# Rotary halves exchanged by DMA, and gates of 20 experts spread by DMA

## The diff under test

Local layers: the heads' columns are laid out so that the two halves of a head lie on neighbouring partitions. Each projection is made once, with half the matmuls; the sine product is copied by two DMAs with a partition stride of two, which swap neighbours, and is then subtracted from the cosine product. Three of the eight sums move from GpSimd to VectorE. The clamp of the norms becomes a floor in the logarithm's bias and a minimum on the inverse. The split weights shrink from 5 to 3 column blocks a layer.

Experts: 12 experts are done as before. For the other 20, the gate rows go to DRAM once and come back two at a time as DMAs that broadcast them over the partitions; VectorE rectifies and gates straight from PSUM.

```diff
-def hidden_by(x):
-
-    return min(NE, AHEAD + 5 * (x + 1) // 7)
+HELD = (0, 1, 2, 3, 4, 7, 10, 13, 16, 19, 22, 25)
+DIRECT = tuple(x for x in range(NE) if x not in HELD)
+GATE_SLOTS = 4
+PAIRS_AHEAD_OF_WEIGHTS = 5
...
+                def widen_gates(pair):
+                    first, slot = DIRECT[2 * pair], pair % GATE_SLOTS
+                    if pair >= GATE_SLOTS:
+                        sp.wait_ge(gated, DIRECT[2 * (pair - GATE_SLOTS) + 1] + 1)
+                    sp.dma_start(wide_gates[slot], gate_rows[first:first + 2].partition_broadcast(P)).then_inc(wide_here[slot], 16)
...
+                c.local[0].load(sp, d)
+                sp.wait_ge(rows_ready, 1)
+                sp.dma_start(gate_rows, gate_rows_in[:]).then_inc(rows_written, 16)
+                sp.wait_ge(rows_written, 16)
+                for pair in range(PAIRS_AHEAD_OF_WEIGHTS):
+                    widen_gates(pair)
+                c.local[1].load(sp, d)
+                for pair in range(PAIRS_AHEAD_OF_WEIGHTS, len(DIRECT) // 2):
+                    widen_gates(pair)
                 c.local_consts.load(sp, d)
-                for layer in c.local:
-                    layer.load(sp, d)
...
+                    if x in HELD:
...
+                        nc.vector.tensor_tensor(hg[x % BEHIND][:], h[n][:], g_ps[n % 2], ALU.mult).then_inc(gated, 1)
+                    else:
...
+                        nc.vector.scalar_tensor_tensor(out=hg[x % BEHIND][:], in0=h_ps[n % len(H_BANKS)], scalar=0.0, in1=wide_gates[slot][:, n % 2],
+                                                       op0=ALU.max, op1=ALU.mult).then_inc(gated, 1)
...
-L_SPLIT = 5 * INNER
+L_SPLIT = 3 * INNER
-TH = 3
+TH = 4
+ADD_ON_VECTOR = (5, 6, 7)
...
+                    def exchange(i):
+                        sp.wait_ge(sines, 2 * NT * l + i + 1)
+                        if i >= TH:
+                            sp.wait_ge(*summed(l, i - TH))
...
+                        for n in range(2):
+                            sp.dma_start(exchanged[i % TH][n:P:2], th[i % TH][1 - n:P:2, 1]).then_inc(exchange_here[i % TH], 16)
...
-                        nc.gpsimd.tensor_tensor(tsum[mm % 2][:] if q else qf[:, mm], th[i % TH][:, 0], th[i % TH][:, 1],
-                                                ALU.add).then_inc(k_summed if q else q_summed, 1)
+                        pool.wait_ge(exchange_here[i % TH], n_exchanged(l, i))
+                        nc.gpsimd.tensor_tensor(tsum[mm % 2][:] if q else qf[:, mm], th[i % TH][:, 0], exchanged[i % TH][:],
+                                                ALU.subtract).then_inc(k_summed if q else q_summed, 1)
...
+                        nc.gpsimd.tensor_scalar(rinv[mm % 2][:], rinv[mm % 2][:], INVERSE_LIMIT, None, ALU.min).then_inc(k_limited, 1)
...
-                        for half in range(2):
-                            last = multiply(bank[2 * (i % 2) + half], w.columns(q, half, P * mm, P), hx_parts, parts)
+                        last = multiply(bank[i % TH], w.columns(q, P * mm, P), hx_parts, parts)
...
-                    for i in range(4):
+                    for i in range(7):
                         turn_halves(i)
...
+                    add_halves(5)
                     turn_halves(7)
...
+                    add_halves(6)
                     maxima(0)
-                    read_key_norm(3)
+                    add_halves(7)
                     maxima(1)
```

More of the change, by code:

```diff
@@ L965 @@
 LOW_ON_VECTOR = (3, 11, 19, 27, 29, 31)
-def hidden_by(x):
-    return min(NE, AHEAD + 5 * (x + 1) // 7)
-def new_hidden(x):
-    return range(hidden_by(x - 1), hidden_by(x))
+HELD = (0, 1, 2, 3, 4, 7, 10, 13, 16, 19, 22, 25)
+DIRECT = tuple(x for x in range(NE) if x not in HELD)
+DIRECT_LEAD = 2
+GATE_SLOTS = 4
+PAIRS_AHEAD_OF_WEIGHTS = 5
 def lows_before(x):
@@ L984 @@
 WARM_PRODUCTS = 2
-SPLIT_BESIDE = range(2, 2 + 3 * 10, 3)
+SPLIT_BESIDE = range(2, 2 + 5 * 6, 5)
 def phase_experts(c, d):
@@ L1005, in phase_experts @@
         x2_parts = ph.sb("x2_parts", [P, 2, T], F16)
-        h = [ph.sb(f"hidden{k}", [P, T]) for k in range(AHEAD + 2)]
+        h = [ph.sb(f"hidden{k}", [P, T]) for k in range(AHEAD)]
+        gate_rows_in, gate_rows = ph.sb("gate_rows_in", [NE, T]), nc.dram_tensor("gate_rows", (NE, T), F32, kind="Internal").ap()
+        wide_gates = [c.values[:, 2 * T * n:2 * T * n + 2 * T].rearrange("p (k t) -> p k t", k=2) for n in range(GATE_SLOTS)]
+        gate_rest_done, rows_ready, rows_written = (ph.sem(f"p3_{n}") for n in ("gate_rest", "gate_rows_ready", "gate_rows_written"))
+        wide_here = [ph.sem(f"p3_gates_wide{n}") for n in range(GATE_SLOTS)]
         hg = [ph.sb(f"hidden_gated{k}", [P, T]) for k in range(BEHIND)]
@@ L1046, in multiply, with hidden_held, hidden_direct, spread_gates @@
                     return nc.tensor.matmul(to, parts[:, 0, of], by[:, 0], start=False, stop=stop)
[L1048 to L1056, removed]
+                def hidden_held(n):
+                    x = HELD[n]
+                    if n >= len(H_BANKS):
+                        pe.wait_ge(rectified, n - len(H_BANKS) + 1)
+                    multiply(h_ps[n % len(H_BANKS)], c.key_parts, slice(P * x, P * x + P), x2_parts, True, True).then_inc(h_ready, 1)
+                def hidden_direct(n):
+                    x = DIRECT[n]
+                    if n >= len(H_BANKS):
+                        pe.wait_ge(gated, DIRECT[n - len(H_BANKS)] + 1)
+                    else:
+                        pe.wait_ge(rectified, AHEAD)
+                    multiply(h_ps[n % len(H_BANKS)], c.key_parts, slice(P * x, P * x + P), x2_parts, True, True).then_inc(h_ready, 1)
+                def spread_gates(n):
+                    if n >= 2:
+                        pe.wait_ge(gated, HELD[n - 2] + 1)
+                    nc.tensor.matmul(g_ps[n % 2], c.pick[:, HELD[n]], gate_parts[:], start=True, stop=True).then_inc(spread, 1)
                 def apply_values(x):
@@ L1078, in _ @@
                 pe.wait_ge(x2_low, 1)
-                for x in range(AHEAD // 2):
-                    hidden(x)
+                for n in range(AHEAD // 2):
+                    hidden_held(n)
                 pe.wait_ge(gate_ready, 1)
@@ L1084, in _ @@
                 last.then_inc(gate_turned, 1)
-                for x in range(AHEAD // 2, AHEAD):
-                    hidden(x)
+                for n in range(AHEAD // 2, AHEAD):
+                    hidden_held(n)
                 pe.wait_ge(gate_mid, 2)
@@ L1089, in _ @@
                 for x in range(NE + BEHIND):
[L1090 to L1093, removed]
+                    if x in HELD:
+                        spread_gates(HELD.index(x))
+                    if x + DIRECT_LEAD in DIRECT:
+                        hidden_direct(DIRECT.index(x + DIRECT_LEAD))
                     if x >= NE + BEHIND - 2:
-                        pe.wait_ge(rectified, NE)
+                        pe.wait_ge(gated, NE)
                         norm.keep_warm(x - NE - BEHIND + 3)
@@ L1120, in _ @@
                 nc.scalar.activation(e[:], logit_ps, ACT.Exp, scale=-1.0).then_inc(exped, 1)
-                for x in range(AHEAD):
-                    if x == AHEAD - 3:
+                for n in range(AHEAD):
+                    if n == AHEAD - 4:
+                        act.wait_ge(gate_rest_done, 1)
+                        nc.scalar.activation(gate_rows_in[:], gate_ps, ACT.Copy, scale=HIDDEN_SCALE / (WEIGHT_SCALE * X2_SCALE)).then_inc(rows_ready, 1)
+                    if n == AHEAD - 3:
                         act.wait_ge(gate_mid, 1)
                         nc.scalar.activation(gate_parts[NE:2 * NE, :], mid[:], ACT.Copy).then_inc(gate_mid, 1)
-                    rectify(x)
+                    rectify(n)
                 for x in range(NE):
-                    for n in new_hidden(x):
-                        rectify(n)
                     narrow(x)
@@ L1178, in _ @@
                 then(nc.vector.tensor_copy(gate_parts[0:NE, :], gate_ps))
-                then(nc.vector.tensor_tensor(rest[:], gate_ps, gate_parts[0:NE, :], ALU.subtract))
+                nc.vector.tensor_tensor(rest[:], gate_ps, gate_parts[0:NE, :], ALU.subtract).then_inc(gate_rest_done, 1)
+                dve.wait_ge(gate_rest_done, 1)
                 nc.vector.tensor_copy(mid[:], rest[:]).then_inc(gate_mid, 1)
@@ L1196, in _ @@
                                 dve.wait_ge(low, n)
-                    nc.vector.tensor_tensor(hg[x % BEHIND][:], h[x % (AHEAD + 2)][:], g_ps[x % 2], ALU.mult).then_inc(gated, 1)
+                    if x in HELD:
+                        n = HELD.index(x)
+                        dve.wait_ge(rectified, n + 1)
+                        dve.wait_ge(spread, n + 1)
+                        nc.vector.tensor_tensor(hg[x % BEHIND][:], h[n][:], g_ps[n % 2], ALU.mult).then_inc(gated, 1)
+                    else:
+                        n = DIRECT.index(x)
+                        slot = n // 2 % GATE_SLOTS
```

(142 more changed lines are left out.)

58 lines of the change are left out of this document (21 added, 37 removed).

## The computation

```python
# experts: top 4 of 32, gates by sigmoid
sel = sigmoid(x2 @ sel_w)
scores, idx = top_k(sel, 4)
gate = (one_hot(idx, 32) * scores[..., None]).sum(-2)
h = relu(einsum('bsd,edh->bseh', x2, keys))
moe_out = einsum('bseh,ehd,bse->bsd', h, values, gate)

# local layer, twice: 8 heads of 64
q, k, v = split(shift_token(x) @ wqkv, 3)
q = q / clip(norm(q), 1e-12) * q_scale        # k alike
rotate_half = lambda x: concatenate([-x[..., 32:], x[..., :32]])
q = q * cos * scale + rotate_half(q) * sin * scale
k = k * cos / scale + rotate_half(k) * sin / scale
o = local_attention(q * 8, k, v)              # window 64, softmax
x = x + o @ wo
```

## The kernel as it stood

| what | before |
|---|---|
| median time of three runs | 376.31 us |
| time of the profiled execution | 375.75 us |
| span of its slowest core | 374.0 us |
| PE busy | 345.4 us (92%) |
| DVE busy | 243.5 us (65%) |
| ACT busy | 216.7 us (58%) |
| POOL busy | 135.3 us (36%) |
| DMA moved | 21.22 MB |

### Profiler output for the unedited kernel

One profiled execution on the slowest core, in us unless ns is written; L12 is line 12 of the kernel. 1 busy time (PEld: TensorE's weight loads), 2 busy tenths in 40 slices (PEclk: granted clock), 3 DMA queues, 4 the chain that ended last, 5 costly groups with the idle time before them and its releaser, 6 DMA issues. The chain is left out here.

```text
span 374.0 us, 5960 instructions; the slowest of 8 cores (371.7 to 374.0 us)
## 1 busy us (share of the span) xinstructions
PE 345.4 (92%) x2130; PEld 172.6 (46%) x2130; DVE 243.5 (65%) x486; ACT 216.7 (58%) x482; POOL 135.3 (36%) x140
## 2 busy tenths in 40 slices
PE   4988779999999999899999899689999999999995
PEld 3554222332322324444444566355356765356763
DVE  0599886886576443577987337927668547867642
ACT  2751243563565775489887367423598472598463
POOL 5067535364200000018887102204865202855400
PEclk9999999999999999999999989999999999999999
DMA  7584990000000000795000000000130000120000
GB/s 173 164 217 119 322 283 10 1 0 3 0 2 0 3 0 0 221 305 197 2 0 2 2 1 0 2 0 2 28 73 3 2 0 0 30 60 12 5 0 28
DMA packets 8406, 21.22 MB, mean 57 GB/s; under 512 B 1420, under 2 KB 5004, under 8 KB 7596
## 3 DMA queue, kind: packets, MB, share of 16 engines
q1 hardware_dynamic: 8232, 20.70, 19.4%
q10 hardware_dynamic: 144, 0.13, 0.1%
HBM read 16.76 MB, written 2.88 MB: 53 GB/s over the span
## 5 line engine op out<-in xcount | busy, mean ns | idle before, releaser
L792 ACT ACTIVATE probs<-psum 128x512 f32<-128x512 f32 x64 | 37.6, 596 | 39.6 <-PE psum L612 34.7
L882 DVE TENSOR_REDUCE row_max<-psum 128x1 f32<-128x512 f32 x64 | 40.9, 684 | 11.8 <-PE psum L592 11.5
L1037 POOL TENSOR_TENSOR hidden_parts<-hidden_gated,hidden_parts 128x512 f16<-128x512 f32 x26 | 32.3, 1260 | 23.5 <-ACT hidden_parts L1114 23.5
L2093 ACT ACTIVATE l_probs<-psum,l_negmax,l_rq 128x128 f32<-128x128 f32 x64 | 28.4, 458 | 5.5 <-DVE l_negmax L2191 5.5
L503 POOL TENSOR_TENSOR rot<-turned_halves 128x512 f32<-128x512 f32 x16 | 20.4, 1300 | 16.6 <-DVE turned_halves L876 16.6
L1197 DVE TENSOR_TENSOR hidden_gated<-hidden,psum 128x512 f32<-128x512 f32 x32 | 21.2, 683 | 6.1 <-PE psum L1056 4.8
L1788 POOL TENSOR_TENSOR l_probs<-l_probs,l_prob_inverse 128x256 f32<-128x256 f32 x32 | 19.0, 614 | 16.5 <-DVE l_prob_inverse L2196 16.5
L509 POOL TENSOR_TENSOR rot_lo<-rot,rot_hi 128x512 f16<-128x512 f32 x16 | 18.4, 1159 | 18.2 <-ACT rot_hi L785 18.2
L610 PE MATMUL psum<-rot_hi,angle_hi 128*128 128x512 f16 x64 | 24.6, 385 | 0.0
L611 PE MATMUL psum<-rot_lo,angle_hi 128*128 128x512 f16 x64 | 24.3, 379 | 0.0
L612 PE MATMUL psum<-rot_hi,angle_lo 128*128 128x512 f16 x64 | 24.3, 379 | 0.0
(11 more groups left out here) (347 smaller groups left out, 833.1 us busy)
## 6 DMA issues: line engine op xcount, KB each, us to landing
l_weights<-in_l_weights SPq DMA_DIRECT2D x2, 2075.5 KB, 17.9
keys<-in_keys SPq DMA_DIRECT2D x1, 2048.0 KB, 12.6
values<-in_values SPq DMA_DIRECT2D x1, 2048.0 KB, 18.8
values<-values SPq DMA_DIRECT2D x14, 128.0 KB, 2.3
l_consts<-in_l_consts SPq DMA_DIRECT2D x1, 1104.0 KB, 7.7
ss_weights<-in_ss_weights SPq DMA_DIRECT2D x1, 949.0 KB, 5.4
q_slots<-values SPq DMA_DIRECT2D x6, 128.0 KB, 4.1
k_slots<-values SPq DMA_DIRECT2D x6, 128.0 KB, 4.2
```

Source lines behind the costliest of these rows:

```text
L792: nc.scalar.activation(probs[(4 * t + j) % 3][:, 2 * pair + rr], score_banks(t, j, pair)[rr], ACT.Exp, scale=SCALE).then_inc(exped, 1)
L882: nc.vector.tensor_reduce(row_max[:, k, pair, rr:rr + 1], rough_banks(u, k)[rr], AX_X, ALU.max).then_inc(maxed, 1)
L1037: nc.gpsimd.tensor_tensor(hg_parts[x % (BEHIND + 1)][:, 1], hg[x % BEHIND][:], hg_parts[x % (BEHIND + 1)][:, 0], ALU.subtract).then_inc(po ...
L2093: last = nc.scalar.activation(probs[u % 2][:, slot], score[u % 2][n][:, P * e:P * e + P], ACT.Exp, bias=negmax[u % 2][:, slot:slot + 1], s ...
```

## A guess before measuring

It took TensorE to bound the expert loop, with GpSimd nearly full after, and the chain to keys 0 and 1 to bound the local layers' first scores. 376.3 - 3 - 7.6 = 365.7 us; predicted 365.5, range 360.5 to 371.5.

## Measured

New time over old: 1.0104, so slower.

The changed kernel takes 379.68 us, the median of four runs (378.95 to 382.07), against 376.32 us for the kernel before (375.42 to 376.71). The ratio is 1.0104, 95% interval 1.0067 to 1.0142. The forecast was 365.5 us.

A forecast was written before the change was run, and what follows sets the result against it.

The forecast's parts named there:

- The expert loop: Expert loop, TensorE without gaps: 20 fewer gate products take 4.2 us off the path, of which 3 us count.
- The gates' way back from DRAM: First direct expert: rows ready near 164 us, due near 170, enough for two transfers of 2.3 us each, though tight.
- the local layer's chain: Local layers, first square to first scores: keys 0 and 1 done near 268.4 us, 4.4 us sooner than 272.97.
- A minimum: GpSimd, local layers: four added a layer, two between the fourth exchange near 263 us and keys 0 and 1 near 268.4.
- one copy of 0.6 us: Local layers: a copy of values queued behind the first exponentials costs 0.6 us, leaving 3.8 us gained a layer.
- the unlikely side: Slower, chance 0.08: 6 us exchanges hold GpSimd's sums, TensorE loses its clock, gates come late; 11 us eaten, ending at 379 us.
- The exchanges: Local layers: about 3 us behind every sine product, the issue of both DMAs plus 2.3 us.

## Looking back

### Why the prediction was wrong

The main cause of the slowdown is GpSimd's chain to the keys in the local layers, and its largest part is the four minima that the change adds to each layer. Each lasts 1.49 us; two stand ahead of the first scores and one ahead of the fourth. Without them the kernel takes 368.8 us instead of 379.7, 2% faster than before.

- **The expert loop was forecast to gain 3 us, and came near it.** With the experts' part alone, over the old local layers, the local layers start 2.6 us sooner (medians over the cores, 250.2 instead of 252.8 us) and the kernel takes 374.4 us against 376.2. With the whole change they start at 248.4 us, 4.4 us sooner; whether the rest comes from fewer weights to split wasn't tried. On the slowest core it was 3.2 us. The gates' way back from DRAM was sized at 2.3 us a transfer, but the broadcasts landed 8.5 us after their issue at the median. That they still came in time, with VectorE waiting 0.7 us for them in all, is owed to slack and not to the forecast's figure.
- **The step that failed is the local layer's chain, forecast to bring the first scores 4.4 us sooner.** Counted from the first projection they were forecast after 268.4 - 254.0 = 14.4 us, with keys 0 and 1 as the last wait, and came after 17.7 us (19.0 before). Two terms account for most of it. A minimum was given about 0.8 us, from no measured row: the forecast had GpSimd do one sum, two normalisations and two minima between the fourth exchange, at 263 us, and 268.4 us, and with 1.27 us for each of the first three that leaves 0.8 for each minimum. It measures 1.49 us, and two of them come 1.4 us later. And one query sum of 1.26 us on GpSimd was left out: a semaphore shared by two sums, one on GpSimd and one on VectorE, makes the scores wait for both. That is read from the trace; no run parted the semaphore. With minima of 0.845 us, on half the columns, the kernel takes 371.8 us. So the size of this one term is enough to turn the sign; the 365.5 us forecast would still be missed by 6 us.
- **Behind the first scores the forecast counted only one copy of 0.6 us, and 4.3 us were lost.** From first to fifth scores it takes 13.8 us instead of 9.5. The last normalisation on GpSimd now has a minimum of 1.49 us in front of it, behind the first probabilities, and the fourth scores wait for it, where the exponentials used to end last. The second scores wait for VectorE's last key sum, one of the three that were moved there and priced at nothing behind the first scores: with neither minima nor exchanges, and the clock never down in the layers, they still come 3.8 us behind the first, instead of 2.5.
- **The clock was named only as part of the unlikely side.** Half the projection products and a longer wait left TensorE idle for 3.8 us ahead of the first scores, and the next 4 us were granted 0.57 of the clock. With filler products in the idle stretches the kernel takes 374.5 us, so the low clock costs 5.2 us of the total, and holding it is enough by itself to turn the sign. It follows from the chain: in the kernel with neither minima nor exchanges, and no fillers, it fell on no core in the local layers; without the minima alone it still fell once on six of the eight cores. The forecast's unlikely side ended at 379 us, but by exchanges of 6 us and late gates, and neither came; that the measured 379.7 us lies beside it is luck.
- **The exchanges were sized rightly (2.8 us from the end of the first sine product to the first sum, 2.1 of them from issue to landing, where 3 and 2.3 were assumed), but they weigh more than a latency.** Without them, and with the minima left in, the kernel takes 372.4 us, 7.3 us less. Without both it takes 366.4 us, 13.3 us less, not 10.9 + 7.3 = 18.2. The difference of 4.9 us is close to the 5.2 us of clock, which each of the two can win back, but not all of it is clock: the first scores come 2.8 us sooner without minima, 2.0 without exchanges and 4.0 without both (medians over the cores, first layer).

The sum that fits, on the slowest cores of the two profiles: they lose 3.0 us in the first layer, from 57.1 to 60.1, and about as much in the second (first projection to the second half of the output projection: 47.1 us instead of 43.8), against 3.2 us gained ahead of them. That makes 3.1 us of loss, for 3.4 measured.

### What to carry to other kernels

When TensorE's work is cut in a stretch whose other engines stay as they are, what ends last becomes the longest chain of the others; list that engine's queue in order, with measured durations for every new operation, down to the last wait of each consumer. A small elementwise operation that moves from VectorE to an engine that is nearly the chain itself can cost more than the matmuls saved: here the minima cost 10.9 us, beside 48 products of 0.208 us, 10 us, taken off TensorE. The idle it leaves can cost clock as well. When two engines count up one semaphore, a wait for its count waits for the slower of them.

### What the runs showed that was not expected

- A minimum against a constant on GpSimd, one input and one output of 128x512 f32, takes 1.49 us, longer than the product of two such tensors (1.27 us). With 256 columns it takes 0.845 us; from these two sizes, an estimate is 2.5 us for 1,000 columns and 0.2 us besides. The Trainium skill, "GPSIMD Engine Reference", § 3.1, traces the cost of `tensor_tensor` to its two inputs, 4497 ns for 2,048 elements; a quarter of that, as an estimate for 512, is 1.12 us, near the trace's 1.27. By that rule an operation with one input would be the cheaper; this one is not.
- DMAs with a partition stride of two in both source and destination land 2.1 us after issue at the median (1.9 to 2.4), as fast as the contiguous shifts of values of the same 128 KB (2.4 us in the same run). The Trainium skill, "DMA: Bandwidth & Descriptors", "Anatomy of one DMA", gives about 2.0 us as the fixed part on its software path; the trace, on SyncE's queue, is close to that.
- In this kernel, behind one idle stretch of 3.8 us in work that was otherwise dense, the clock went from 1.00 to 0.57 for the next 4 us. With 18 products that nothing reads in that stretch it stayed at 1.00.
